# First overflow tile of the experts: from a loop body to a ninth straight step

### What is the reference?

```
tokens = x.reshape(-1, 512)                       # 512 tokens, E = 8 experts
expert = argmax(softmax(tokens @ Wr + br)); max_prob = its probability
h = relu(tokens @ W1[e] + b1[e])                  # 512 -> 1024
y = h @ W2[e] + b2[e]                             # 1024 -> 512
x = x + max_prob * y[of the token's expert]
```

### What was edited?

The first overflow tile becomes a ninth straight step of all engines and is always done, whatever n_over is: its rows are transposed ahead of the down of expert 7, its up follows that down, and its own down stands last. SyncE loads its weights and rows without asking n_over first. The loop stays for overflow tiles after the first, so it is now skipped where n_over is 1, and the reading of n_over on TensorE, VectorE and GpSimd stands behind the ninth step.

```diff
--- before.py
+++ after.py
@@ -308,12 +308,11 @@
 
             sp.wait_ge(plan_ready, 1)
             n_over = sp.value_load(plan_i[0:1, 2 * OVER:2 * OVER + 1], min_val=0, max_val=OVER)
-            with sp.If(n_over > 0):
-                e = sp.value_load(plan_i[0:1, 0:1], min_val=0, max_val=E - 1)
-                load_up(2, e, o_w_in)
-                load_down(2, e, o_w_in)
-                tile = sp.value_load(plan_i[0:1, OVER:OVER + 1], min_val=0, max_val=E * CAP - 1)
-                load_slots(3, tile, o_xs_in)
+            e = sp.value_load(plan_i[0:1, 0:1], min_val=0, max_val=E - 1)
+            load_up(2, e, o_w_in)
+            load_down(2, e, o_w_in)
+            tile = sp.value_load(plan_i[0:1, OVER:OVER + 1], min_val=0, max_val=E * CAP - 1)
+            load_slots(3, tile, o_xs_in)
             for k in range(2, E):
                 s = k % 2
 
@@ -442,15 +441,17 @@
             for k in range(E):
                 pool.wait_ge(y_ready, k + 1)
                 store_y(k % 3, k % 2).then_inc(y_out[k % 2], 16)
+            pool.wait_ge(y_ready, E + 1)
+            store_y(3, 0).then_inc(y_out[0], 16)
             n_over = pool.value_load(plan_i[0:1, 2 * OVER:2 * OVER + 1], min_val=0, max_val=OVER)
-            with pool.If(n_over > 0):
-                with pool.Fori(0, n_over) as i:
+            with pool.If(n_over > 1):
+                with pool.Fori(1, n_over) as i:
                     pool.wait_ge(y_ready, i + E + 1)
                     nc.gpsimd.tensor_tensor(out=turn[:, :], in0=power[:, :], in1=power[:, :], op=ALU.mult)
                     store_y(3, 0).then_inc(y_out[0], 16)
                     pool.wait_ge(y_out[0], i * 16 + 16 * (E // 2 + 1))
             for s in range(2):
-                pool.wait_ge(y_out[s], 16 * (E // 2))
+                pool.wait_ge(y_out[s], 16 * ((E + 2 - s) // 2))
 
 
         @block.scalar
@@ -865,17 +866,21 @@
                 nc.vector.scalar_tensor_tensor(y, y, xs[x][:, AT_RP:AT_RP + 1], xs[x][:, D:2 * D], ALU.mult, ALU.add
                                                ).then_inc(y_ready, 1)
 
-            for k in range(E + 1):
-                if k < E:
+            for k in range(E + 2):
+                if k <= E:
                     take_x(k)
-                if k:
+                if k == E + 1:
+                    take_y(2, 3, E, o_w_in, 64, E // 2 * 16)
+                elif k:
                     take_y((k - 1) % 2, (k - 1) % 3, k - 1, down_in[(k - 1) % 2], (k + 1) // 2 * 32, (k - 1) // 2 * 16)
                 if k < E:
                     take_hidden(k % 2, k, up_in[k % 2], k // 2 * 32 + 32)
-            linked = own[0] + own[1]
+                elif k == E:
+                    take_hidden(2, E, o_w_in, 64)
+            linked = own[0] + own[1] - 1
             n_over = dve.value_load(plan_i[0:1, 2 * OVER:2 * OVER + 1], min_val=0, max_val=OVER)
-            with dve.If(n_over > 0):
-                with dve.Fori(0, n_over) as i:
+            with dve.If(n_over > 1):
+                with dve.Fori(1, n_over) as i:
                     chain(linked + i, 0)
                     take_x(i + E)
                     take_hidden(2, i + E, o_w_in, i * 64 + 64)
@@ -1157,16 +1162,22 @@
                               start=j == 0, stop=j == J - 1)
                 last.then_inc(y_done, 1)
 
-            for k in range(E + 1):
+            for k in range(E + 2):
                 if k < E:
                     transpose_x(k % 3, k, xs_in[k % 3], k // 3 * 16 + 16)
-                if k:
+                elif k == E:
+                    transpose_x(3, E, o_xs_in, 16)
+                if k == E + 1:
+                    down(2, E, o_w_in, 64)
+                elif k:
                     down((k - 1) % 2, k - 1, down_in[(k - 1) % 2], (k + 1) // 2 * 32)
                 if k < E:
                     up(k % 2, k, up_in[k % 2], k // 2 * 32 + 32)
+                elif k == E:
+                    up(2, E, o_w_in, 64)
             n_over = pe.value_load(plan_i[0:1, 2 * OVER:2 * OVER + 1], min_val=0, max_val=OVER)
-            with pe.If(n_over > 0):
-                with pe.Fori(0, n_over) as i:
+            with pe.If(n_over > 1):
+                with pe.Fori(1, n_over) as i:
                     transpose_x(3, i + E, o_xs_in, i * 16 + 16)
                     up(2, i + E, o_w_in, i * 64 + 64)
                     down(2, i + E, o_w_in, i * 64 + 64)
```

### What does the profiler show before the change?

One profiled execution on the slowest core, in us unless ns is written; L12 is line 12 of the kernel. 1 busy time (PEld: TensorE's weight loads), 2 busy tenths in 40 slices (PEclk: granted clock), 3 DMA queues, 4 the chain that ended last, 5 costly groups with the idle time before them and its releaser, 6 DMA issues.

```text
span 817.9 us, 20067 instructions
## 1 busy us (share of the span) xinstructions
PE 753.4 (92%) x8112; PEld 629.0 (77%) x8112; DVE 390.1 (48%) x781; ACT 408.3 (50%) x2111; POOL 176.3 (22%) x144
## 2 busy tenths in 40 slices
PE   3999999999999999999999999999947429999986
PEld 3888888879788888878888887888835328768664
DVE  5455455464566455556554564664532622322221
ACT  1368667774668777547777864687760100000000
POOL 4024224231223322212323221232210020000000
PEclk9999999999999999999999999999967758999998
DMA  8161122011121401112231111134009369999800
GB/s 296 53 257 54 55 81 100 28 54 53 53 77 55 126 32 54 52 53 59 73 105 53 53 53 54 51 81 105 2 1 340 124 174 358 331 375 361 306 8 4
DMA packets 42155, 94.19 MB, mean 115 GB/s; under 512 B 13006, under 2 KB 13006, under 8 KB 42064
## 3 DMA queue, kind: packets, MB, share of 16 engines
q1 hardware_dynamic: 40768, 89.77, 32.9%
q0 software_dynamic: 1296, 3.15, 1.6%
HBM read 71.90 MB, written 22.32 MB: 115 GB/s over the span
## 4 chain that ended last, share of the span: by engine, by line
PE 86%; issue 6%; ACT 3%; DMA 2%; DVE 1%; POOL 1%; POOLq 0%; SPq 0%; ACTq 0%
PE ps_proj L927 23%; PE ps_proj L941 21%; PE ps_s L958 9%; PE ps_pv L972 8%; PE ps_s L1145 7%; PE ps_pv L1156 7%; ACT e_sb L465 3%; PE ps_m L1043 3%; PE ps_m L1026 2%; PE ps_m L903 2%; PE ps_m L993 1%; DMA ctx_raw<-in_ctx_t 1%; DMA slots<-x_row,slot_i 1%; PE ps_m L1063 1%; PE ps_m L1032 1%
## 5 line engine op out<-in xcount | busy, mean ns | idle before, releaser
L465 ACT ACTIVATE e_sb<-ps_s,nmax 128x128 f32<-128x128 f32 x1024 | 358.3, 401 | 178.5 <-DVE nmax L609 178.5
L465 ACT ACTIVATION_READ_ACCUMULATOR e_sb<-ps_s,nmax 128x1 f32 x1024 | 246.8, 241 | 0.0
L609 DVE TENSOR_REDUCE nmax<-ps_s 128x4 f32<-128x512 f32 x256 | 159.0, 684 | 77.7 <-PE ps_s L958 77.7
L376 POOL TENSOR_TENSOR v_scaled<-v_raw,rz 128x512 f32<-128x512 f32 x64 | 68.0, 1063 | 435.8 <-issue 249.5
L927 PE MATMUL ps_proj<-ctx_hi,wk_hi 128*128 128x256 f32 x512 | 148.9, 291 | 6.5 <-POOL ctx_lo L361 6.5
L927 PE MATMUL ps_proj<-ctx_lo,wk_hi 128*128 128x256 f32 x512 | 145.6, 284 | 0.0
L927 PE MATMUL ps_proj<-ctx_hi,wk_lo 128*128 128x256 f32 x512 | 145.5, 284 | 0.0
L927 PEld LDWEIGHTS ps_proj<-ctx_hi,wk_hi 128*128 128x128 f32 x512 | 98.9, 193 | 10.1 <-POOL ctx_lo L361 7.0
L941 PE MATMUL ps_proj<-wv_hi,ctx_hi 128*128 128x512 f32 x256 | 104.2, 407 | 0.0
L941 PE MATMUL ps_proj<-wv_lo,ctx_hi 128*128 128x512 f32 x256 | 99.8, 390 | 0.0
L941 PE MATMUL ps_proj<-wv_hi,ctx_lo 128*128 128x512 f32 x256 | 99.7, 390 | 0.0
(11 more groups left out here) (128 smaller groups left out, 674.0 us busy)
## 6 DMA issues: line engine op xcount, KB each, us to landing
w<-in_w SPq DMA_DIRECT2D x18, 2048.0 KB, 9.1
slots<-x_row SPq DMA_DIRECT2D x32, 513.0 KB, 6.5
ctx_raw<-in_ctx_t SPq DMA_DIRECT2D x32, 512.0 KB, 4.1
xs<-slots SPq DMA_DIRECT2D x9, 513.0 KB, 4.8
wqkv<-in_wqkv_t SPq DMA_DIRECT2D x1, 3072.0 KB, 15.8
b<-in_b SPq DMA_DIRECT2D x9, 256.0 KB, 10.8
wkv_raw<-in_wk SPq DMA_DIRECT2D x1, 1024.0 KB, 7.5
wq_sb<-in_wq SPq DMA_DIRECT2D x1, 1024.0 KB, 9.5
```

The costliest lines, as they stand in the source:

```text
L376: nc.gpsimd.tensor_tensor(out=v_scaled[:, t % 2, :].rearrange("p (h d) -> p h d", d=DH), in0=v_raw[:, t % 4, :].rearrange("p (h d) -> p h ...
L465: last = nc.scalar.activation(e_sb[:, t % 2, h * L:(h + 1) * L], ps_s[k][:, g, :], ACT.Exp, bias=nmax[:, t % 2, h:h + 1], scale=1.0, accum ...
L609: nc.vector.tensor_reduce(nmax[:, t % 2, :].rearrange("p (g k) -> p k g", k=G)[:, k, :], ps_s[k][:, :, :], AX, ALU.max, negate=True).then_ ...
```

### How long did it take before?

| | |
|---|---|
| time, three executions | 815.1, 815.4, 818.35 us (median 815.4) |
| the profiled execution | 819.63 us, span 817.9 us |
| granted TensorE clock, mean over the span | 0.96 |
| TensorE busy (PE) | 753.4 us, 92% of the span |
| VectorE (DVE), ScalarE (ACT), GpSimd (POOL) busy | 390.1, 408.3, 176.3 us |
| expert weight loads | 18, of 2 MB each |

### What was expected?

The prediction took TensorE to set the time in the part that changes. From 815.4 us it took 4.3 us off the chain and 0.2 us behind the last store, giving 810.9 us, range 808.8 to 812.8 us.

### Did it help?

Change in run time: -0.49%.

Nineteen executions of each kernel: 812.53 us median (810.82 to 815.73) with the change, 817.13 us (813.02 to 818.94) before. The ratio is 0.9951, with a 95% interval of 0.9937 to 0.9964: 0.49% faster, between 2.9 and 5.1 us of 817.13. It is not the ratio of the two medians, which lie 4.60 us or 0.56% apart; the means, 812.80 and 816.88 us, lie 4.07 us or 0.50% apart. The profiled execution took 815.26 us (819.63 before), its span is 813.4 us (817.9 before).

A forecast was written before the change was run, and what follows sets the result against it.

The forecast's parts named there:

- The chain: Overflow tile behind expert 7: TensorE runs without pause, last result picked up about 807.0 us instead of 811.35, 4.3 us less.
- Pause and half clock as one cause: Last up, behind the 2.34 us pause: half clock follows the pause; weaving saves 2.3 us waiting plus 1.9 us half clock.
- The tail: Kernel's end: n_over read hidden behind the last store's landing, a loop's closing test gone; 0 to 1 us gained, 0.2 counted.
- strongest way to a slower kernel: Kernel's end: n_over read and jumps not covered by the store's landing, about 817 us; chance of slower 0.03.
- the base: Time of the kernel before, from which the sum subtracts its gains: 815.4 us.
- The likeliest case: Whole kernel: faster by over 0.5%, under 811.3 us, chance 0.6; within 0.5% had 0.37.

### Why was the prediction right, and where it missed?

**Main cause of the measured 0.49%.** Before, VectorE copied the transposed rows of the overflow tile only after it had evicted expert 7's result, so TensorE stood still for 2.34 us and then ran the tile's first product (up) partly at 1.2 GHz, for 9.03 us instead of 7.14 us. The ninth straight step has the rows copied 5.5 us early, and both are gone: 2.34 + 1.89 + 0.10 us for the loop's own seam = 4.33 us. Counted from the end of the first expert's up to the pick-up of the last result, the kernel took 126.84 us before and 122.51 us after. Weaving, that is doing the tile's transposes and row copy ahead of expert 7's second product (down), is enough for nearly all of it: with only the transposes and the row copy moved, and up and down still in the loop, the stretch took 122.61 us and the kernel 814.09 us against 818.53 us. Leaving the loop without weaving gave about half: 124.50 us, and 815.94 us against 818.53 us.

**The chain (right).** The prediction had the tile's products follow expert 7's with nothing between, and the last result picked up at about 807.0 us instead of 811.35. It came at 807.15, in a trace that ran 0.13 us later from the end of the first up on. It said 4.3 us off the chain, and 4.33 us came.

**Pause and half clock as one cause (right; the clock's share is smaller than it was put).** The prediction took the half clock for a consequence of the pause, and put 1.9 us on it. A full-clock up behind a short pause took 7.41 us, so 9.03 - 7.41 = 1.62 us is clock, and the other 0.27 us came behind a short pause as well. The half clock followed the length of the pause and not the loop. A pause of 2.01 us with no loop near it gave an up of 9.04 us; one of 1.67 us in the loop gave 7.41 us, and so did 1.73 us outside it. These are one trace each, and the times of 10 to 12 executions of each of the three kernels side with them: ratios to the kernel before of 0.9988 (0.9975 to 1.0000), 0.9981 (0.9969 to 0.9993) and 0.9968 (0.9955 to 0.9981), where the opposite clock would have given about 0.997, 1.000 and 0.9988. The granted clock was 0.50 in a stretch of the up behind the two long pauses and 1.00 throughout behind the two short ones. Why the line falls between 1.73 and 2.01 us, and whether it would fall there elsewhere in a kernel, stays open. The Trainium skill, "TensorE: Matmul & The Clock Gate", section "Loop structure matters more than you think", says that a long DMA wait between matmuls turns the engine cold, so that the next ones run slower, and that groups which follow at once keep it warm. The traces agree for the pauses of 2.01 and 2.34 us, which were waits for VectorE, and for none; pauses of 1.67 and 1.73 us left the clock full.

**My own expectation after the result (wrong).** Knowing the result, I expected that the tile, moved out of the loop but left in the old order, would pause and run at half clock again, and gain at most 0.7 us. It gained 2.6 us. Leaving the loop shortened the pause from 2.34 to 1.73 us, of which VectorE's idle time of 0.43 us at the loop's entry is the part that the trace shows, and that was enough to keep the full clock. So there are two ways to save the 1.62 us of clock, and either is sufficient: shorten the pause by leaving the loop, or take it away by weaving.

**The tail (right).** The prediction's strongest way to a slower kernel was that reading the overflow count and jumping over unused loops at the end would show. It did not: with both taken out on all engines the time from the last store's issue to the end was 3.97 us, and 3.98 us with them. The forecast had 0 to 1 us gained behind the store and counted 0.2; from the last pick-up to the end it took 6.25 us instead of 6.55, so 0.30. This goes with the pass through the loop: 6.50 to 6.57 us in the four traces whose last tile ran in it, 6.24 to 6.27 us in the four without. That it is the loop's close on GpSimd is the likely reading; no run takes it out alone.

**The step that failed: the base, and a chance hung on it.** The sum started from 815.4 us, the median of three executions between 815.1 and 818.35, though the profiled execution took 819.63. Nineteen executions put the kernel before at 817.13 us, so this term was 1.73 us too low; the gain, 4.5 us in the sum and 4.63 us in the traces, was 0.1 us too small. The one less the other is the 1.6 us by which 810.9 us missed the measured 812.53, and the range of 808.8 to 812.8 us held the time only at its edge. The likeliest case was given as faster by over 0.5%, with 0.6, and that case did not come: 0.49% was measured. The forecast gain of 4.5 us was itself only 0.55% of 815.4, too close to the line for 0.6. Which side of it a measurement falls on is luck here: the medians say 0.56%, the interval is 0.36 to 0.63%.

### What carries over to other kernels?

When the last tile of a pipelined sequence is done in a loop of its own, look at what the engine that copies and evicts for TensorE does first: here one copy late in VectorE's order cost TensorE 2.34 us of waiting and 1.9 us behind it. Price such a pause by the product behind it as well as by itself, and look at the granted clock there; here 0.28 us of pause decided whether 1.63 us of clock was paid. Code in a loop or behind a branch is not slow as such: with its inputs made ready ahead, the up and down in the loop were within 0.1 us of straight code, and the loop cost 0.3 us more at the kernel's end. And take the base of a sum from more than three executions where the change is worth half a per cent: their median was 1.73 us off here, over a third of the gain.

### What did the hardware show that I had not expected?

- In the four traces with a pause, the up behind it took 7.41 us (twice) or 9.03 and 9.04 us, with nothing between. An extra VectorE copy of 0.36 us lengthened TensorE's pause from 1.73 to 2.01 us and the product behind it from 7.41 to 9.04 us; the granted clock fell only after the product had started, to 0.72 on average over its first 1.88 us, then 0.50 over the next 2 us, and was back at 1.00 for its end. During the pause itself it was 1.00.
- Three unread products of 0.83 us in all, put into the pause, saved 1.63 us of the stretch, as much as ten products of 2.40 us did (one trace each, 125.21 us both).
- The entry to the loop, with the reading of the count and its branches, left VectorE idle for 0.43 us. The Trainium skill, "Advanced Engine Details and Errata", section "Control Flow Timing", has about 108 ns for a compare-and-branch; no run here times one alone.
- A plain VectorE copy of 400 columns took 0.36 us, and the copy of 512 columns out of the transposes' bank 0.68 us.
